# Key norms from a few rows, spread back by 0/1 matrices, with a new prologue, load order and order of steps, in a two-layer kernel on eight cores

## What was changed

- The squares of the keys are summed like those of the queries, into 32 rows per pair of head pairs, in one bank with the queries (`norms`); VectorE clamps the bank at 1e-24, ScalarE makes the inverse norms by Ln and Exp on 64 rows x 256, and products with 0/1 matrices (`pick0`, `pick1`) spread them over the 128 rows in two banks, from which `k_final` multiplies the keys. Both `k_final` now stand in the second part of `f_norms`.
- The first layer's query and key weights are stored by pair of heads and loaded in two parts, with the rotary tables between them; the other loads keep their order and places, with the index one higher.
- VectorE copies the first activations before it scales the rotary tables.
- MERGE and C_STEPS are rewritten; their steps stay the same ones.

Cut from the diff: names of buffers and semaphores, weight waits told by name instead of number, and the packing of the layer's weights.

```diff
--- before.py
+++ after.py
@@ -71,9 +71,11 @@
 
         [("ident", 128), ("zeros", 128), ("qs", 2), ("ks", 2)],
 
-        [("fq0", INNER), ("fk0", INNER)],
-
-        [("block", 128), ("heads", QN_ROWS), ("fv0", INNER), ("band", SW)],
+        [(f"fqk0_{p}", 256) for p in range(2)],
+
+        [(f"fqk0_{p}", 256) for p in range(2, FP)],
+
+        [("pick0", 128), ("pick1", 128), ("heads0", QN_ROWS), ("heads1", QN_ROWS), ("fv0", INNER), ("band", SW)],
 
         [("wl", 32), ("wq", PLANES * 128), ("wk", PLANES * 128), ("wv", 128), ("bq", PLANES), ("bl", 1)],
 
@@ -83,8 +85,8 @@
 
         rest = [("fo", FP * D), ("w1", 2 * HID), ("w2", HC * D), ("lg", 1), ("lb", 1), ("b1", 2 * HC), ("b2", 1)]
         if l > 0:
-            rest = [(n, INNER) for n in ("fq", "fk", "fv")] + rest
-        parts.append([(f"{n}{l}", w) for n, w in rest])
+            rest = [(f"fqk{l}_{p}", 256) for p in range(FP)] + [(f"fv{l}", INNER)] + rest
+        parts.append([(n if n[:3] in ("fqk", "fv1") else f"{n}{l}", w) for n, w in rest])
 
     parts.append([("inp", 2 * DI + 2 * NS + MH), ("cw", XCONV * TAPS), ("cwb", (XBC - XCONV) * TAPS * 128),
                   ("cb", XBC), ("dtb", MH), ("alog", MH),
...
@@ -138,21 +140,21 @@
 QUAD = [step for step in A_STEPS if step[0] == "a_max" or step[0] == "a_exp" and step[1] < GROUPS]
 C_STEPS = [
     ("c_dt", 0), ("c_expert", 0), ("c_expert", 1), ("c_dt", 1), ("c_conv", 0), ("c_conv", 1), ("c_conv_bc",),
-    ("c_decay", 0), ("c_expert", 2), ("c_decay", 1), ("c_z",), ("c_mix", 0), ("c_mix", 1), ("c_expert", 3),
-    ("c_rows",), ("c_weight", 0), ("c_mix", 2), ("c_weight", 1), ("c_weight", 2), ("c_decay", 2), ("c_expert", 4),
-    ("c_decay", 3), ("c_state", 0), ("c_squares", 0), ("c_state", 1), ("c_state", 2), ("c_state", 3), ("c_mix", 3),
-    ("c_state", 4), ("c_y", 0), ("c_mix", 4), ("c_state", 5), ("c_weight", 3), ("c_state", 6), ("c_state", 7),
-    ("c_expert", 5), ("c_expert", 6), ("c_expert", 7), ("c_out", 0), ("c_y", 1), ("c_mix", 5), ("c_weight", 4),
-    ("c_weight", 5), ("c_squares", 1), ("c_mix", 6), ("c_weight", 6), ("c_mix", 7), ("c_gate",), ("c_end", 0),
-    ("c_weight", 7), ("c_rstd",), ("c_end", 1), ("c_out", 1),
+    ("c_decay", 0), ("c_expert", 2), ("c_decay", 1), ("c_z",), ("c_mix", 0), ("c_rows",), ("c_mix", 1),
+    ("c_weight", 0), ("c_weight", 1), ("c_mix", 2), ("c_weight", 2), ("c_weight", 3), ("c_decay", 2), ("c_decay", 3),
+    ("c_weight", 4), ("c_expert", 3), ("c_state", 0), ("c_state", 1), ("c_state", 2), ("c_state", 3), ("c_mix", 3),
+    ("c_expert", 4), ("c_y", 0), ("c_mix", 4), ("c_y", 1), ("c_expert", 5), ("c_state", 4), ("c_state", 5),
+    ("c_mix", 5), ("c_weight", 5), ("c_expert", 6), ("c_mix", 6), ("c_state", 6), ("c_state", 7), ("c_mix", 7),
+    ("c_squares", 0), ("c_expert", 7), ("c_out", 0), ("c_squares", 1), ("c_gate",), ("c_out", 1), ("c_weight", 6),
+    ("c_end", 0), ("c_end", 1), ("c_rstd",), ("c_weight", 7),
 ]
 
 
 
 
 MERGE = (
-    "a110a011a00a11a1101a100100a00101100101a10a01a10a011a001a010a1101a000011a1a100101101a0a1a01a0a0a1a010"
-    "ac010101"
+    "110a01a10a10a110a10a1a01a1010a101a010a110001010a11a0110a0110a10a011010101a010a01010a1010a0a0a0a10a0a"
+    "0110c101"
 )
 
 
...
@@ -307,6 +309,12 @@
         S.update({("swapped", b, i): sem(f"swapped_{b}_{i}") for b in range(NB) for i in range(NSIN)})
         weights_in = [sem(f"weights_in{i}") for i in range(len(spans))]
         tables_in = sem("tables_in")
+
+        def weights(name):
+
+            at, _ = place[name]
+            return weights_in[next(i for i, (a, e) in enumerate(spans) if a <= at < e)]
+
         setup, c_setup = sem("setup"), sem("c_setup")
         consts = sem("consts")
         spacer = sem("spacer")
...
@@ -402,8 +410,8 @@
 
             def f_proj(l, b, p):
 
-                if p == 0 and b == 0:
-                    pe.wait_ge(weights_in[(1, 6)[l]], 16)
+                if p == 0 or p == 2 and l == 0:
+                    pe.wait_ge(weights(f"fqk{l}_{p}"), 16)
                 if p == 0 and l == 0:
                     pe.wait_ge(S["first_low"], 1)
                     pe.wait_ge(S["first_high"], 1)
@@ -411,41 +419,43 @@
                     pe.wait_ge(S["shifted", b], 2 * l)
                 pe.wait_ge(*bank_free(("f_qk", l, b, p)))
                 t, full = bank_to_fill(("f_qk", l, b, p))
-                mm(t[:, 0:SEQ], wt(f"fq{l}")[:, p * 128:p * 128 + 128], hT[:, b, :], start=True, stop=True)
-                mm(t[:, SEQ:], wt(f"fk{l}")[:, p * 128:p * 128 + 128], hT[:, b, :], start=True,
-                   stop=True).then_inc(full, 1)
-                if p == 2:
-                    k_norm(l, b, 0)
-
-            def k_norm(l, b, g):
-
-                if l == 0 and b == 0 and g == 0:
-                    pe.wait_ge(weights_in[2], 16)
-                pe.wait_ge(S["squared", b], l * FP + 2 * g + 2)
-                pe.wait_ge(*bank_free(("k_norm", l, b, g)))
-                t, full = bank_to_fill(("k_norm", l, b, g))
-                mm(rows2(t[:, :]), wt("block"), squares[:, b, 2 * g:2 * g + 2, 1, :], start=True,
-                   stop=True).then_inc(full, 1)
-
+                mm(t[:, 0:SEQ], wt(f"fqk{l}_{p}")[:, 0:128], hT[:, b, :], start=True, stop=True)
+                mm(t[:, SEQ:], wt(f"fqk{l}_{p}")[:, 128:256], hT[:, b, :], start=True, stop=True).then_inc(full, 1)
             def f_norms(l, b, part):
                 if part == 0:
 
+                    if l == 0:
+                        pe.wait_ge(weights("pick0"), 16)
                     pe.wait_ge(S["squared", b], (l + 1) * FP)
-                    pe.wait_ge(*bank_free(("q_norm", l, b)))
-                    t, full = bank_to_fill(("q_norm", l, b))
+                    pe.wait_ge(*bank_free(("norms", l, b)))
+                    t, full = bank_to_fill(("norms", l, b))
                     for p in range(FP):
-                        m = mm(t[QN_ROWS * p:QN_ROWS * p + QN_ROWS, 0:SEQ], wt("heads"), squares[:, b, p, 0, :],
-                               start=True, stop=True)
+                        mm(t[QN_ROWS * p:QN_ROWS * p + QN_ROWS, 0:SEQ], wt("heads0"), squares[:, b, p, 0, :],
+                           start=True, stop=True)
+                    for j in range(2):
+                        for g in range(2):
+                            m = mm(t[QN_ROWS * g:QN_ROWS * g + QN_ROWS, SEQ:], wt(f"heads{j}"),
+                                   squares[:, b, 2 * g + j, 1, :], start=(j == 0), stop=(j == 1))
                     m.then_inc(full, 1)
-                    k_norm(l, b, 1)
-                    return
-
-                pe.wait_ge(S["q_norm2", b], l + 1)
+                    return
+
+                pe.wait_ge(S["norms", b], l + 1)
                 pe.wait_ge(*bank_free(("q_normT", l, b)))
                 t, full = bank_to_fill(("q_normT", l, b))
                 for j in range(2):
-                    m = pe.transpose(t[:, j * 128:j * 128 + 128], hn[:, tokens(b)][:, j * 128:j * 128 + 128], ident)
+                    m = pe.transpose(t[:, j * 128:j * 128 + 128], norms[:, b, j * 128:j * 128 + 128], ident)
                 m.then_inc(full, 1)
+                pe.wait_ge(S["k_rnorm", b], 2 * (l + 1))
+                for g in range(2):
+                    pe.wait_ge(*bank_free(("k_scale", l, b, g)))
+                for j in range(2):
+                    for g in range(2):
+                        t, full = bank_to_fill(("k_scale", l, b, g))
+                        rows = slice(QN_ROWS * g, QN_ROWS * g + QN_ROWS)
+                        m = mm(t[:, j * SEQ:j * SEQ + SEQ], wt(f"pick{j}")[rows, :], norms[rows, b, SEQ:], start=True,
+                               stop=True)
+                        if j == 1:
+                            m.then_inc(full, 1)
 
             def f_v(l, b):
 
...
@@ -921,24 +931,10 @@
                 act.wait_ge(S["x_kept"], 1)
                 act.sem_inc(free, 1)
 
-            def k_rnorm(l, b, g):
-
-                k = l * 2 + g
-                if k >= 1:
-                    act.wait_ge(S["k_final", b], k)
-                act.wait_ge(*bank_filled(("k_norm", l, b, g)))
-                t, free = bank_to_read(("k_norm", l, b, g))
-                A(kn[:, b, :], t[:, :], ACT.Relu, bias=LESS).then_inc(S["k_rnorm", b], 1)
-                act.wait_ge(S["k_rnorm", b], 3 * k + 1)
-                act.sem_inc(free, 1)
-                A(kn[:, b, :], kn[:, b, :], ACT.Ln, scale=NORM_SHIFT, bias=LEAST_SHIFTED).then_inc(S["k_rnorm", b], 1)
-                act.wait_ge(S["k_rnorm", b], 3 * k + 2)
-                A(kn[:, b, :], kn[:, b, :], ACT.Exp, scale=-0.5, bias=HALF_SHIFT).then_inc(S["k_rnorm", b], 1)
-
             def c_weights():
 
                 log_exp()
-                act.wait_ge(weights_in[7], 16)
+                act.wait_ge(weights("inp"), 16)
                 A(neg_a, neg_a, ACT.Exp).then_inc(c_setup, 1)
 
             def f_proj(l, b, p):
@@ -953,14 +949,15 @@
                     .then_inc(S["squared", b], 1)
```

(112 more changed lines are left out.)

## The computation

```python
xn = layernorm(x)                       # x: 16 x 256 x 128, f32
s  = attention_A(xn)                    # 16 heads of 8, keys and values from a latent of 32
g  = silu(local_net(xn))                # 2 layers of the code below
x  = x + s * g
xn = layernorm(x)
x  = x + mamba2(xn) * silu(mixture_of_8_experts(xn))

def layer(x, wqkv, qs, ksc, wo, ...):   # local_net: 8 heads of 64, window 64
    q, k, v = split(shift_token(x) @ wqkv)
    q = q / max(norm(q), 1e-12) * qs    # norm over the 64 elements of a head
    k = k / max(norm(k), 1e-12) * ksc
    q, k = rotary_xpos(q, k)
    x = x + local_attention(q, k, v) @ wo
    h = layernorm(shift_token(x)) * lg + lb
    a, g = split(h @ w1 + b1)
    return x + (a * gelu(g)) @ w2 + b2
```

## Baseline

| | before |
|---|---|
| device time, median (range) of 2 runs | 240.29 us (240.1 to 240.47) |
| profiled execution, its own time | 239.65 us |
| its span, slowest core (all cores) | 238.1 us (231.0 to 238.1) |
| busy in the span: TensorE, VectorE, ScalarE, GpSimd | 197.8, 148.9, 138.6, 48.6 us |
| chain of waits, by engine | PE 42%, DVE 23%, ACT 18%, issue 7%, DMA 5%, POOL 2% |
| chain of waits, first DMA: the rotary tables | 4% of the span |

### Profiler output for the unedited kernel

One profiled execution on the slowest core, in us unless ns is written; L12 is line 12 of the kernel. 1 busy time (PEld: TensorE's weight loads), 2 busy tenths in 40 slices (PEclk: granted clock), 3 DMA queues, 4 the chain that ended last, 5 costly groups with the idle time before them and its releaser, 6 DMA issues.

```text
span 238.1 us, 4134 instructions; the slowest of 8 cores (231.0 to 238.1 us)
## 1 busy us (share of the span) xinstructions
PE 197.8 (83%) x1404; PEld 125.2 (53%) x1404; DVE 148.9 (63%) x429; ACT 138.6 (58%) x306; POOL 48.6 (20%) x53
## 2 busy tenths in 40 slices
PE   6399986967659999999799646999989799978863
PEld 2165552535447866656246334865667354546453
DVE  2355695892762475899637744234555539989973
ACT  3036618196764169367885985526767654991291
POOL 2006423023133000028700333610000000006300
PEclk9859999797956999999799977599999799999995
DMA  6812303995000000033312000000000000000001
GB/s 145 277 46 89 132 1 107 290 332 162 0 3 0 1 6 0 0 113 131 112 44 47 4 1 3 0 3 3 0 4 0 0 0 0 0 3 0 3 0 45
DMA packets 5013, 12.54 MB, mean 53 GB/s; under 512 B 864, under 2 KB 1408, under 8 KB 4736
## 3 DMA queue, kind: packets, MB, share of 16 engines
q1 hardware_dynamic: 4992, 12.28, 16.2%
HBM read 6.74 MB, written 0.26 MB: 29 GB/s over the span
## 4 chain that ended last, share of the span: by engine, by line
PE 42%; DVE 23%; ACT 18%; issue 7%; DMA 5%; POOL 2%; SPq 1%; DVEq 0%; ACTq 0%
DVE MS L1290 5%; PE bank L488 5%; ACT PT L1063 4%; DVE nmax L1388 4%; DMA MS<-tables 4%; PE bank L470 3%; PE bank L531 3%; DVE heads L1581 3%; PE bank L748 3%; PE bank L503 3%; PE bank L455 3%; ACT L881 2%; ACT MS L989 2%; PE quad L634 2%; PE quad L612 2%
## 5 line engine op out<-in xcount | busy, mean ns | idle before, releaser
L1631 POOL TENSOR_TENSOR QK<-QK,swapped 128x512 f32<-128x512 f32 x16 | 21.1, 1332 | 62.2 <-DMA swapped<-sines 62.1
L989 ACT ACTIVATE MS<-MS,fnm 128x128 f32<-128x128 f32 x64 | 25.0, 392 | 9.3 <-DVE fnm L1298 8.5
L1657 POOL TENSOR_TENSOR MS<-MS,frs 128x512 f32<-128x512 f32 x16 | 17.0, 1061 | 51.1 <-DVE frs L1301 51.1
L1290 DVE CUSTOM_DVE_ANT_0 MS<-bank,W,qn 128x128 f32<-128x128 f32 x64 | 18.7, 348 | 7.8 <-PE bank L470 6.4
L488 PE MATMUL bank<-W,MS 128*128 128x128 f32 x64 | 14.6, 370 | 10.0 <-POOL MS L1657 6.9
L952 ACT ACTIVATE squares<-bank 128x512 f32<-128x512 f32 x16 | 9.5, 595 | 19.0 <-DVE sines L1249 18.7
L1388 DVE TENSOR_REDUCE nmax<-quad 128x4 f32<-128x1024 f32 x16 | 18.8, 1217 | 2.3 <-PE quad L612 1.9
L1063 ACT ACTIVATE PT<-quad 128x1024 f32<-128x1024 f32 x16 | 15.5, 1020 | 5.6 <-PE quad L634 5.2
L1305 DVE COPY squares<-bank 128x256 f32<-128x256 f32 x16 | 6.8, 425 | 18.7 <-PE bank L507 18.6
L470 PE MATMUL bank<-QK 64*64 64x64 f32 (+2 forms) x256 | 14.7, 285 | 3.7 <-DVEq L1297 3.5
L1000 ACT ACTIVATE PP<-bank 128x512 f32<-128x512 f32 x16 | 9.5, 593 | 12.5 <-PE bank L488 12.5
(11 more groups left out here) (214 smaller groups left out, 436.9 us busy)
## 6 DMA issues: line engine op xcount, KB each, us to landing
swapped<-sines SPq DMA_DIRECT2D x32, 128.0 KB, 2.1
W<-w SPq DMA_DIRECT2D x1, 1562.0 KB, 16.9
W<-w SPq DMA_DIRECT2D x1, 1561.5 KB, 12.2
V<-V SPq DMA_DIRECT2D x8, 128.0 KB, 2.5
W<-w SPq DMA_DIRECT2D x1, 793.5 KB, 7.2
W<-w SPq DMA_DIRECT2D x1, 594.5 KB, 10.1
W<-w SPq DMA_DIRECT2D x1, 512.0 KB, 7.4
MS<-tables SPq DMA_DIRECT2D x1, 512.0 KB, 8.4
```

Source lines behind the costliest of these rows:

```text
L989: m = A(P, P, ACT.Exp, bias=pair_rows(fnm, b, s)[:, i:i + 1], accum_out=pair_rows(fsum, b, s)[:, i:i + 1])
L1290: dve.tensor_tensor_reduce(pair(MS, b, s)[:, c], t[:, a:a + 128], wt("band")[:, i % 2 * 128:i % 2 * 128 + 128], qn[:, 2 * b + i % 2, h:h + ...
L1631: gp.tensor_tensor(QK[:, p, :, tokens(b)], QK[:, p, :, tokens(b)], swapped[:, b, k % NSIN, :, :], ALU.add)\
L1657: gp.tensor_tensor(P, P, pair_rows(frs, b, s - 1).unsqueeze(2).to_broadcast([128, 4, 128]), ALU.mult)\
```

## On the chip

Run time went down by 4.7%.

| | before | after |
|---|---|---|
| device time, median (range) | 240.11 us (238.28 to 241.42, 10 runs) | 228.28 us (227.25 to 229.39, 12 runs) |
| ratio, 95% interval | | 0.953 (0.9501 to 0.9559) |
| profiled execution, its own time | 239.65 us | 227.75 us |
| its span, slowest core (all cores) | 238.1 us (231.0 to 238.1) | 226.0 us (221.3 to 226.0) |
| busy: TensorE, VectorE, ScalarE, GpSimd | 197.8, 148.9, 138.6, 48.6 us | 194.9, 147.4, 124.0, 47.3 us |

The kernel is 11.8 us faster by the medians, 4.7% by the ratio. In some executions of any of these kernels the cores of one die run longer at a lower clock; the ratios, and the medians of the experiments, leave such executions out, and the profiled execution after is a mild one (the medians of its two dies are 222.2 and 225.5 us, and its time is that of the others).

What follows compares the result with a forecast made beforehand. Prediction: dependencies between engines hold the kernel, TensorE being the largest part of the chain of waits; 240.3 - 3 (prologue) - 4.5 (norms) = 232.8 us, 8 times in 10 within 226.5 to 239.5 us.

Steps and rivals of the forecast that it cites:

- The prologue: Start of the kernel: copying first activations before scaling rotary tables starts the first turn 3.9 us earlier, counted as 3 us.
- swaps that meet weight loads under way: In the prologue: swaps meet weight loads still under way, so 3.9 us earlier is counted as 3 us.
- The norms: Key norms, two layers by two sequences: smaller ScalarE operations, net 1.5 us at each of three places, 4.5 us gained.
- three places of the chain of waits: Groups of ScalarE key-norm operations that the chain passes through, each a little over 2 us long.
- the serial new path: Sums, clamp, logarithm, exponential, spreading and scaling before the scores run serially, giving back about 1 us each time.
- TensorE was to be relieved by about 3.5 us: Norm products: TensorE drops 9.5 us of full-row products and adds small and spreading products, by estimate 6 us.
- VectorE's clamp: In the norms: the clamp doubles to 512 columns, about 0.25 us more each time.
- The closing stage: End of the kernel: same operations in another order, counted as nothing.
- The way to slower: TensorE stalls before spreading by 3 us or more in four passes; reordered end loses too: 246 us; slower over 2%: 0.08.

## Afterwards

### Why the time fell by more than the forecast

The forecast was 232.8 us within 226.5 to 239.5; the time is 228.28 us, inside the range and 4.5 us below its middle. The main cause of the gain is ScalarE's work on the key norms, which stood in the way of the other engines and was cut from about 4.3 to 0.92 us in each of four passes: with only that time put back, as work that nobody reads, the changed kernel took 234.81 us, 6.4 to 6.7 us more. The second cause is the prologue, about 3 us.

- **The prologue was to give 3 us: right in size, in part by luck.** Put alone on the kernel before it gave 3.0 us (ratio 0.9874), and taken out of the changed kernel it cost 3.1 us. The first turn of the queries and keys came 4.66 us earlier in the profiled cores, where 3.9 us were forecast, because the rotary tables were in VectorE's hands 2.1 us earlier (8.56 instead of 10.64 us) and not about 1 us. The forecast did not see the clock: before, TensorE had stood idle for 3.90 us, its granted clock from 12.0 to 16.5 us was then 0.50 (1.2 GHz), and a pair of projection products took 1.06 us; after, it had been idle for 0.88 us, the clock was 1.00 (2.4 GHz) in the same work and a pair took 0.59 us, so that the first projection was ready 0.25 us after the scaled tables. Of the 4.66 us some 1.6 us were lost on the way to the end, where the forecast took off 0.9 us. Its reason for that, swaps that meet weight loads under way, did not show at the first swap: from its issue to the addition of its result it took 2.74 us before and after. Where the 1.6 us were lost was not traced.
- **The norms were to give 4.5 us: this is the term that was mis-sized.** It was three places of the chain of waits at a little over 2 us (the third was 1.5 us), less 1 us at each for the serial new path. With the old norms put back, and the large weight loads moved out of the way on both sides, the kernel took 7.7 us more (0.9796 against 0.9476 of 240.9 us), and 6.7 us of it came back with ScalarE's time alone. What failed is to take the places in the chain for the price. Counted that way the change would have given nothing: the key norms' sums, inverse norms, spreading and scalings take 11 us of the chain after, as their old form did before. And of the added time that cost 6.4 to 6.7 us only 2.6 us are on the chain themselves; ScalarE's other operations there grew from 9.0 to 11.9 us. A part comes with the clock: in the profiled executions the slowest core was granted 0.881 with the added work and 0.911 without it, and between cores of like clock the cost is 3 to 4 us. That ScalarE's work delays what stands behind it in its program fits these numbers, but was not followed from wait to wait.
- **TensorE was to be relieved by about 3.5 us: wrong.** The products of the norms take 13.5 us busy after and took 12.1 us before; the sums for the keys and their spreading take 10.5 us, the sums of before 9.5 us. The gain came without it.
- **VectorE's clamp was to grow by 0.25 us a pass: right**, 0.42 to 0.68 us in the mean. Not foreseen was that the scaling of the keys became cheaper, 0.86 to 0.69 us in the mean.
- **The closing stage was to give nothing: right**, 51.7 and 51.4 us.
- **The way to slower, that TensorE would stand behind the spreading, did not come about:** it stood idle for 0.1 us in all ahead of the spreading products of the four passes.
- **The new order of the merged stage was given no term; it was not neutral.** With the old norms and the rest of the change the kernel took 239.42 us, no better than before, and the new orders alone made it 1.4% slower. One reason could be shown: the new order issues 4.1 MB of weight loads ahead of the last swap of the first layer, so that the swap's result was added at 45.27 us and VectorE, which scales the keys early under the old norms, stood idle for 6.68 us. With the loads moved behind the swap the old norms took 236.71 us. The new norms scale the keys at 49.49 us, after the late swap, and lose nothing by it: moving the loads under them gave 228.41 us, as without. How much the order is worth under the new norms stays open, because they were not run in the old order; under the old norms, prologue and order with late loads are 0.8% faster than the prologue alone, and the intervals overlap.

### What to carry to other kernels

The places of an operation in the chain of waits do not give its price. Six operations on all 128 rows, with only two different values in a column, cost this kernel some 6.5 us, although ScalarE was busy for 58% of the span and their time, put back, showed on the chain with 2.6 us only. Removed work is priced by putting its time back as work that nobody reads. When a change rewrites an order as well, run the order without the rest of the change: here it lost 1.4%, and part of the gain could have been put down to it. A small transfer that somebody waits for should not be issued behind large loads of its queue, or its first user has to stand late in the program.

### What the hardware showed

- A swap of 128 KB lands 2.1 us after its issue in the usual case. Issued behind 4.1 MB of loads on the same queue, its result came into use 13.5 us after the issue. The Trainium skill, in "DMA: Bandwidth & Descriptors", section "Two DMAs through the same engine are not ordered", says that within one queue of a DMA engine descriptors start in order; this trace agrees: the loads were issued from 25.97 us, the swap at 31.75 us, and GpSimd could add its result at 45.27 us.
- VectorE's scaling of the keys took 0.66 to 1.40 us with both operands in SBUF; the two long ones, 1.40 and 1.29 us, ran beside GpSimd's additions. With one operand in PSUM all eight took 0.68 to 0.69 us, one of them beside an addition of GpSimd too. The timeline of before:

```profile
28.29 2.94 POOL L1631 TENSOR_TENSOR QK<-QK,swapped 128x512 f32<-128x512 f32 x2
...
28.71 1.40 DVE L1236 TENSOR_TENSOR QK<-QK,kn 128x512 f32<-128x512 f32 x1 [1.75 <-ACT kn L936]
...
114.31 4.25 POOL L1631 TENSOR_TENSOR QK<-QK,swapped 128x512 f32<-128x512 f32 x3 [1.54 <-DMA swapped<-sines]
...
114.83 1.29 DVE L1236 TENSOR_TENSOR QK<-QK,kn 128x512 f32<-128x512 f32 x1 [0.21 <-ACT kn L936]
```

and of after:

```profile
112.11 0.69 DVE L1233 TENSOR_TENSOR QK<-QK,bank 128x512 f32<-128x512 f32 x1 [0.21 <-DVE QK L1233]
...
112.22 1.28 POOL L1621 TENSOR_TENSOR QK<-QK,swapped 128x512 f32<-128x512 f32 x1 [3.40 <-DMA swapped<-sines]
```

The view of the line of the scaling after, with shortest, median and longest duration in ns:

```profile
L1233 DVE TENSOR_TENSOR QK<-QK,bank x8: 678/686/687, 35.2 to 129.9; 128x512 f32<-128x512 f32 x8
```

The Trainium skill, in "SBUF — State Buffer", section "Who interferes with whom", says that a VectorE instruction with two SBUF inputs contends with a GpSimd instruction that reads SBUF, and one with at most one such input, outside some modes, does not. These rows agree.
